# A two-layer token kernel: a new opening with plain fp32 projections on four column groups

### Which function is being tuned?

```python
# layer L0: rank-16 adapters, one pair (A, B) per batch
Bx    = einsum('bnr', x, B0[id0])                 # r = 16
c     = einsum('bnr,bor->bno', Bx, A0[id0])
H     = c @ W0.T + b0
z     = c @ A                                     # 32 columns
# routing: only odd tokens are anchors
H_s   = H[:, 1::2, :8]
d_s   = einsum('bar,er->bae', z[:, 1::2], LiMEs)
logits = 0.5 * H_s / max|H_s| + 0.5 * d_s / max|d_s|     # maxima over everything
probs  = softmax(logits)
w      = probs * sigmoid((probs - second_best(probs)) / 0.5)
w      = w / (sum(w) + 1e-9)
p_mix  = repeat(w, 2, axis=1) @ LiMEs
x1     = x + H + ((z * p_mix) @ Bmat) * 0.5
# layer L1: base product plus a rank-16 adapter, then int8
y   = x1 @ Wb.T + bb + (x1 @ A1[id1].T) @ B1[id1].T
a_s = max|y| / 127 per token;  a = round(y / a_s)
out = x1 + (a @ W8.T) * a_s * ws
```

### What was edited?

Only the odd tiles are projected in the opening, in plain fp32 without a split, eight 128x32 weight blocks on four column groups of 32 output partitions. Sixteen of the 32 columns are those of `B0`, the other sixteen those of `A1`. `W0`, laid out in halves, is loaded right behind the odd tiles, and `x` of the odd tiles 2 to 7 is loaded again later with its batch. The even tile of a batch, its factors and its mixing are computed inside the products of the batch before. Layer 2's low-rank columns are no longer a product of `x1`: they come from `x` (the sixteen ridden columns), from the coefficients `c_raw` of the update, and from a small matrix `q`, which is made once in the opening from `A1`, `Bmat`, `b0` and `u` (the product of `W0` and `A0`, now also transposed, L824's successor). The staged weights of layer 2 (`wst`) have five places instead of four, and their loads no longer wait for the splits of `A1` and `B1`.

```diff
+            def project(b, bank, first, piece):
                 for k in range(KC):
-                    last = nc.tensor.matmul(acc[i % 2][0:HR, 0:2 * P], bt[:, k, b, :],
-                                            xs[:, i % 2, k, :, :].rearrange("p c n -> p (c n)"), start=(k == 0), stop=(k == KC - 1))
+                    g = k % CG
+                    last = nc.tensor.matmul(bank[g * 2 * RK:(g + 1) * 2 * RK, first:first + P], bt[:, k, b, :], piece[:, k, :],
+                                            start=(k < CG), stop=(k >= CG))
+            def project_even(b):
+                x_arrived(pe, b)
+                wait_from(pe, x1_made, 4 * (b - 1) + 3)
+                project(b, g_fac(b), 3 * P, xr[b % 3][:, 0, :, :]).then_inc(bxe_done, 1)
+            def low_rank(b):
+                pe.wait_ge(bxe_read, b + 1)
+                nc.tensor.matmul(g_fac(b)[:, 0:P], pz[:, b, :], bx_e[:, b % 2, :], start=True, stop=True)
+                nc.tensor.matmul(g_fac(b)[:, P:2 * P], pz[:, b, :], bx_o[:, b, :], start=True, stop=True)
+            def mixing(b):
+                pe.wait_ge(wtm_ready, b + 1)
+                nc.tensor.matmul(g_fac(b)[:, 2 * P:3 * P], lrep[:, :], wt_m[:, b % 2, :], start=True, stop=True
+                                 ).then_inc(zc_done, 1)
...
+            for i in range(KH):
+                u_part(i)
+            low_rank(0)
+            u_part(KH)
+            u_part(KH + 1)
+            turn_u(0)
+            u_part(KH + 2)
+            u_part(KH + 3)
             pe.wait_ge(gate_ready, 1)
-            nc.tensor.transpose(pT[0:NB * NE, 0:P], gate[:, :, :].rearrange("p b e -> p (b e)"), ident[:, :]).then_inc(wt_done, 1)
...
+            mixing(0)
+            turn_u(1)
+            pe.wait_ge(ut_copied, 2)
             pe.wait_ge(wt_copied, 1)
-            for b in range(5):
-                factors(b)
-                u_part(3 + b)
-            for b in range(5, NB):
-                factors(b)
+            for k in range(KC):
+                last = nc.tensor.matmul(pH[:, P:2 * P], u_t[:, k, :], a1_all(k), start=(k == 0), stop=(k == KC - 1))
+            last.then_inc(qu_done, 1)
...
-            def lora_a(t):
-                for half in range(2):
-                    pe.wait_ge(x1_low, split_order(t, half))
-                    for k in range(half * KH, (half + 1) * KH):
-                        last = nc.tensor.matmul(pH[0:HR, 0:2 * P], a1[:, k, b, :],
-                                                x1h[:, t % 3, k, :, :].rearrange("p c n -> p (c n)"),
-                                                start=(k == 0), stop=(k == KC - 1))
+            def lora_a(b):
+                nc.tensor.matmul(pH[:, 0:2 * P], q[:, b, :], c_raw[:, b % 2, :, :].rearrange("p j n -> p (j n)"), start=True, stop=False)
+                nc.tensor.matmul(pH[:, 0:P], sel[:, :], bx_e[:, b % 2, :], start=False, stop=False)
+                nc.tensor.matmul(pH[:, P:2 * P], sel[:, :], bx_o[:, b, :], start=False, stop=True).then_inc(h_done, 1)
...
                 product(t, 0, range(0, 2))
                 if b >= 1:
                     transpose_a(t - 1)
-                product(t, 0, range(2, KC))
+                product(t, 0, range(2, 4))
+                if b < LAST:
+                    project_even(b + 1)
+                product(t, 0, range(4, KC))
                 lora_b(t, 0)
                 bank_free(t, 1)
-                product(t, 1, range(KC))
+                product(t, 1, range(0, 4))
+                if b < LAST:
+                    low_rank(b + 1)
+                    mixing(b + 1)
+                product(t, 1, range(4, KC))
                 lora_b(t, 1)
-                lora_a(t + 1)
...
                 transpose_a(t)
+                if b < LAST:
+                    lora_a(b + 1)
```

More of the change, by code:

```diff
@@ L26 @@
 NL = NM + NE
[L27 to L31, removed]
+CG = 4
+XST = 6
+WST = 5
 WARM_UP = 28
@@ L82, in ffn_kernel @@
[L82 to L92, removed]
@@ L124, in ffn_kernel @@
-        e16 = at("e16", small + 3.1875, [HR, RK])
+        bt = at("bt", 164, [P, KC, NB, 2 * RK])
+        c1 = at("c1", 172, [P, 2, 2 * P], F32R)
+        c_raw = at("c_raw", 174, [P, 2, 2, P])
+        quant = at("quant", 176, [P, D])
+        scaled = at("scaled", 180, [P, 2, HALF])
+        a_bf = at("a_bf", 184, [P, D], BF16)
+        as_s = at("as_s", 186, [P, 2, 2, P])
+        bx_o = at("bx_o", 188, [P, NB, P])
+        bx_e = at("bx_e", 192, [P, 2, P])
+        pz = at("pz", 193, [P, NB, P])
@@ new lines, in ffn_kernel @@
+        q = at("q", 197, [P, NB, P])
+        ht = at("ht", 201, [P, 2, 2 * P], F32R)
+        pt_s = at("pt_s", 203, [P, 2, P])
+        lrep = at("lrep", 204, [NB * NE, P])
+        wt_s = at("wt_s", 204.5, [NB * NE, P])
+        wt_m = at("wt_m", 205, [NB * NE, 2, P])
+        ident = at("ident", 206, [P, P])
+        sel = at("sel", 206.5, [P, P])
+        ident_bf = at("ident_bf", 207, [P, P], BF16)
+        small = 207.25
+        ws_t = at("ws_t", small, [P, KC])
+        a_scale = at("a_scale", small + 0.03125, [P, NT])
@@ new lines, in ffn_kernel @@
+        a_inv = at("a_inv", small + 0.09375, [P, NT])
+        mag2 = at("mag2", small + 0.15625, [P, NT, 2])
+        mag = at("mag", small + 0.28125, [P, NT])
+        marks = at("marks", small + 0.34375, [P, 4])
+        bmask = at("bmask", small + 0.375, [P, NE])
+        xst = at("xst", 0, [P, XST, KC, P])
+        b0_raw = at("b0_raw", 24, [P, NA0, KC, RK])
+        a0_raw = at("a0_raw", 28, [P, NA0, KC, RK])
+        a1_raw = at("a1_raw", 32, [P, NB, KC, RK])
+        b1_raw = at("b1_raw", 36, [P, D])
@@ new lines, in ffn_kernel @@
+        sp_in = at("sp_in", 40, [RZ + 2, D])
+        sp_hi = at("sp_hi", 44, [RZ + 2, D], F32R)
+        sp_lo = at("sp_lo", 48, [RZ + 2, D], F32R)
+        p_t = at("p_t", 52, [NM, NB, CG, 2 * RK])
+        m1 = at("m1", 56, [P, KC, NM])
+        pl = at("pl", 57.5, [P, NB, 2 * NE])
+        rt = at("rt", 58, [P, KC, 2 * RZ])
+        hs = at("hs", 60, [P, NB, NE])
+        logit = at("logit", 60.25, [P, NB, NE])
+        prob = at("prob", 60.5, [P, NB, NE])
+        gate = at("gate", 60.75, [P, NB, NE])
@@ new lines, in ffn_kernel @@
+        top8 = at("top8", 61, [P, NB, NE])
+        expand = at("expand", 61.25, [NM, NL])
+        amax = at("amax", 61.5, [P, 2])
+        gmax = at("gmax", 61.53125, [P, 2])
+        ginv = at("ginv", 61.5625, [P, 2])
+        stat = at("stat", 61.59375, [P, NB])
+        b0_bc = at("b0_bc", 61.625, [P, NE])
+        part = at("part", 61.65625, [P, 4], I32)
+        iota8 = at("iota8", 61.6875, [P, NE], I32)
+        iota8_f = at("iota8_f", 61.71875, [P, NE])
+        id0_sb = at("id0_sb", 61.75, [1, NB], I32)
@@ L125, in ffn_kernel @@
+        id1_sb = at("id1_sb", 61.78125, [1, NB], I32)
+        e32 = at("e32", 62, [P, 2 * RK])
+        a0_s = at("a0_s", 64, [P, KC, NB, RK])
+        u_raw = at("u_raw", 68, [P, D])
+        u_t = at("u_t", 72, [P, KC, P])
+        qu_s = at("qu_s", 76, [P, P])
+        w0_t = at("w0_t", 104, [P, 2, KC, HALF])
+        w8_raw = at("w8_raw", 96, [P, KC, D // 4], I32)
+        wst = [at(f"wst{s}", kb, [P, 2, HALF]) for s, kb in enumerate((176, 180, 184, 96, 100))]
         bias_g, ones_g = marks[:, 0:1], marks[:, 1:2]
-        a1_rows = a1_raw[:, :, :, :].rearrange("p b k r -> p k b r")
@@ L178, in wait_from, with odd_piece, x_arrived, low_ready @@
                 engine.wait_ge(semaphore, count)
[L180 to L184, removed]
+        def odd_piece(b):
+            return xr[b][:, 1, :, :] if b < 2 else xst[:, b - 2, :, :]
+        def x_arrived(engine, b):
+            if b < 2:
+                engine.wait_ge(xo_in[b], 16)
+                engine.wait_ge(xe_in[b], 16)
+            else:
+                engine.wait_ge(xm_in[b % 3], 16 * ((b - 2) // 3 + 1))
         def split_order(t, half):
+            if t < 2:
+                return 2 * t + half + 1
             return (t // 2) * 4 + half * 2 + t % 2 + 1
+        def low_ready(engine, t, half):
+            if t == 0:
+                engine.wait_ge(x1_first, half + 1)
+            else:
+                engine.wait_ge(x1_low, split_order(t, half) - 2)
         LAST = NB - 1
-        g_use = lambda b, c: NB + 4 * b + c
-        acc_use = lambda b, m: PIECES + 4 * b + m
+        g_fac = lambda b: pG[5 * b % 2]
+        g_upd = lambda b, c: pG[(5 * b + 1 + c) % 2]
+        acc_use = lambda b, m: 4 * b + m
         block = ctx.enter_context(nc.Block())
@@ L203, in _ @@
             sp.dma_start(b0_raw[:, :, :, :], B0).then_inc(b0_in, 16)
[L204 to L209, removed]
-            def load_x(b):
-                sp.dma_start(xr[b % 3][:, :, :, :], x[b]).then_inc(xm_in[b % 3], 16)
-            def load_wb(i):
+            for b in range(4):
+                sp.dma_start(odd_piece(b), x[b, :, 1]).then_inc(xo_in[b], 16)
+            sp.dma_start(a0_raw[:, :, :, :], A0).then_inc(a0_in, 16)
+            for b in range(4, NB):
```

(250 more changed lines are left out.)

496 lines of the change are left out of this document (167 added, 329 removed).

### Where does the old version spend its time?

How to read it: one execution, slowest core, us unless ns; L and a number is a source line. 1 busy time by engine, 2 the same in 40 slices (tenths; PEclk the granted TensorE clock), 3 DMA queues, 4 the chain that set the end, 5 groups by cost and what they waited for, 6 DMA issues and landing times.

```text
span 394.6 us, 5381 instructions
## 1 busy us (share of the span) xinstructions
PE 345.8 (88%) x2045; PEld 278.3 (71%) x2045; DVE 175.6 (45%) x363; ACT 101.6 (26%) x182; POOL 121.7 (31%) x121
## 2 busy tenths in 40 slices
PE   6367546993598989999999999999999999999994
PEld 5245433442487878888888888888888888888883
DVE  4548695126644334351534435063434515343253
ACT  2434330126433231330413132032313113231111
POOL 5570082000716500620242072025206302520234
PEclk9568755997599999999999999999999999999999
DMA  7997976401653030045006203500630360050005
GB/s 236 331 295 231 284 297 159 96 0 20 213 210 130 0 62 0 2 85 190 0 14 171 91 0 57 218 2 5 163 106 2 52 221 2 1 148 0 2 15 200
DMA packets 11778, 42.51 MB, mean 108 GB/s; under 512 B 3302, under 2 KB 3430, under 8 KB 9704
## 3 DMA queue, kind: packets, MB, share of 16 engines
q1 hardware_dynamic: 9504, 39.26, 32.2%
q10 hardware_dynamic: 1480, 1.33, 1.6%
q0 software_dynamic: 768, 1.57, 1.3%
HBM read 28.64 MB, written 8.39 MB: 94 GB/s over the span
## 4 chain that ended last, share of the span: by engine, by line
PE 78%; DVE 8%; POOL 4%; issue 4%; POOLq 2%; ACTq 2%; ACT 1%; DVEq 0%
PE pY L885 15%; PE pY L887 15%; PE pY L886 15%; PE acc L926 12%; PE pY L824 4%; PE pH L874 3%; DVE xs L554 3%; PE pY L900 2%; PE pT L910 2%; PE acc L786 2%; PE pG L864 2%; PE pG L863 2%; ACTq L383 2%; POOL x1h L325 1%; POOL a_raw L294 1%
## 5 line engine op out<-in xcount | busy, mean ns | idle before, releaser
L885 PE MATMUL pY<-wb_hi,x1h 128*128 128x512 f32 x256 | 102.9, 402 | 2.6 <-DVE quant L709 2.6
L887 PE MATMUL pY<-wb_hi,x1h 128*128 128x512 f32 x256 | 100.3, 392 | 0.0
L886 PE MATMUL pY<-wb_lo,x1h 128*128 128x512 f32 x256 | 100.3, 392 | 0.0
L338 POOL TENSOR_TENSOR xr<-scaled,xr 128x512 f32<-128x512 f32 x28 | 35.5, 1289 | 168.1 <-DVE scaled L720 168.1
L697 DVE TENSOR_REDUCE mag<-pY 128x1 f32<-128x512 f32 x32 | 22.1, 692 | 123.2 <-PE pY L900 123.2
L325 POOL TENSOR_TENSOR x1h<-xr,x1h 128x512 fp32r<-128x512 f32 x32 | 42.7, 1370 | 59.7 <-ACT x1h L459 59.7
L488 ACT ACTIVATE a_bf<-quant 128x512 bf16<-128x512 f32 x32 | 19.7, 630 | 152.7 <-DVE quant L709 152.7
L885 PEld LDWEIGHTS pY<-wb_hi,x1h 128*128 128x128 f32 x256 | 48.5, 189 | 11.9 <-DVE quant L709 3.1
L887 PEld LDWEIGHTS pY<-wb_hi,x1h 128*128 128x128 f32 x256 | 48.3, 189 | 10.8
L886 PEld LDWEIGHTS pY<-wb_lo,x1h 128*128 128x128 f32 x256 | 48.5, 190 | 8.7
L926 PE MATMUL acc<-a_t,w_t 128*128 128x256 bf16 x448 | 51.3, 273 | 0.0
(11 more groups left out here) (124 smaller groups left out, 338.0 us busy)
## 6 DMA issues: line engine op xcount, KB each, us to landing
xst<-in_x_dram SPq DMA_DIRECT2D x16, 512.0 KB, 9.9
xr<-in_x_dram SPq DMA_DIRECT2D x8, 1024.0 KB, 4.9
out_dram<-xr SPq DMA_DIRECT2D x7, 1024.0 KB, 3.9
w_t<-in_W_dram SPq DMA_DIRECT2D x8, 512.0 KB, 12.0
wst<-in_Wb_dram SPq DMA_DIRECT2D x8, 512.0 KB, 5.1
lora_r<-b SPq DMA_DIRECT2D x42, 64.0 KB, 2.3
r<-ub SPq DMA_DIRECT2D x21, 64.0 KB, 2.4
w_raw<-in_W_dram SPq DMA_DIRECT2D x1, 1024.0 KB, 4.8
```

The costliest lines, as they stand in the source:

```text
L338: nc.gpsimd.tensor_tensor(view, scaled[:, mp % 2, :].rearrange("p (m j n) -> p m j n", m=2, j=2), view, ALU.add).then_inc(out_ready, 1)
L885: nc.tensor.matmul(pY[half][:, :], hi, wb_hi[:, k, cols], start=(k == 0), stop=False)
L886: nc.tensor.matmul(pY[half][:, :], hi, wb_lo[:, k, cols], start=False, stop=False)
L887: nc.tensor.matmul(pY[half][:, :], lo, wb_hi[:, k, cols], start=False, stop=False)
```

### What were the times without the change?

| what | value |
|---|---|
| median of three runs | 397.85 us |
| the profiled execution, its own time | 396.33 us |
| its span in the trace | 394.6 us |
| PE busy | 345.8 us (88%) |
| DVE busy | 175.6 us (45%) |
| ACT busy | 101.6 us (26%) |
| POOL busy | 121.7 us (31%) |
| PE busy from 0 to 60 us | 34.5 us |
| PE busy from 140 to 380 us | 240 us |
| DMA, read and written in HBM | 28.64 MB and 8.39 MB |

### Did it help?

Change in run time: +8.9%.

The changed kernel takes 432.94 us (four runs, 431.74 to 434.67) against 397.92 us before, a ratio of 1.089 (95% interval 1.0853 to 1.0927). The forecast was 374 us, faster. The profiled execution took 432.54 us, with a span of 430.8 us against 394.6 us before.

What follows compares the result with a forecast made beforehand. Waiting was taken to bound the opening up to 108.4 us, and a constantly busy TensorE the rest. The sum was 397.85 - 38 (opening) + 14 (added matmuls) = 374 us, with 361 to 388 us in 8 cases of 10.

Steps and rivals of the forecast that it cites:

- The step that failed: Main part: from the first base product on TensorE is busy all the time, so every matmul added is paid in full.
- The way in which the time was said to end on the slower side: Whole kernel: first product only at 90 us, no overlap, make_c stalling each batch by 2 us; 420 us, slower 0.05.
- The cost of the added matmuls: Main part: added matmuls less the old low-rank product, net 1.3 to 3.7 us a batch, 14 us taken for seven.
- the gain by overlap: Main part: overlapping column groups cut the added matmuls from 5.9 us to perhaps 3.5 us a batch.
- The gain of the opening: Opening: first base product starts near 70 us instead of 108.4 us, a gain of 38 us.
- The gates: Opening: gates done at 45 us, bounded by gathers, loads and the serial gate arithmetic.
- the product with `W0`: Opening: 16 instructions, some 16 us, running beside the gates and ending near 52 us.
- what stood behind it: Opening, after the product with `W0`: one batch's mixing, transposed u, q, two updates and first splits in series, about 18 us.

### Why was the prediction wrong?

**The main cause.** The change makes TensorE read `x` of the next batch in the first product of a batch, long before anything read it in the kernel before. With three buffers of `x` that load cannot start until the batch three back is summed and stored. So TensorE stands still for 8 us in each of five batches, 40.2 us in all, and then runs for some microseconds at half the clock. With the even projection fed from a tile that is already on the chip, and the matmuls and loads unchanged, the kernel took 380.6 us instead of 432.9 us, and was faster than before. With the wait alone put into the kernel before, and no work added, that kernel went from 397.0 us to 453.1 us. No run gave `x` a fourth buffer, or the even tiles a place of their own.

**The step that failed** is the one that said that TensorE is busy all the time from the first base product on, so that only added matmuls are paid there. It was read from the trace before, where TensorE is busy without a gap from 140 us on (27.4 us of 30 between 110 and 140 us). It was carried over to a program that needs a transfer earlier. From the first base product on the sum had 14 us to pay; the changed kernel took 347.0 us there against 286.2 us, 60.8 us more, and with the wait taken away 296.2 us, 10.0 us more. The time at which the store of one batch frees a buffer and the load of another lands was in the trace before (store issued at 211.22 us, load issued at 215.12 us and 4.8 us long, first use at 229.86 us, so about 10 us of slack), and was not set against the new place of the first use. The way in which the time was said to end on the slower side (a late opening, no overlap, and a stall behind the factors) was another one.

**The clock behind the wait was not in the sum at all.** After an idle stretch of 8 us the granted clock was at its lower level, 1.2 GHz (0.50 of full speed from 167 to 172 us), and the products started every 0.43 us instead of every 0.23 us until it rose to 2.4 GHz. A batch with the wait took 46.60 or 45.49 us, one without it 35.93 us: 10.7 or 9.6 us lost for 8 us of idle time. The Trainium skill, "TensorE: Matmul & The Clock Gate", in its section "HAM oscillation — how this bites in real kernels", tells of waits for DMA that put the array back to half its clock each time; the trace agrees, with 0.43 us against 0.23 us.

**The cost of the added matmuls was put somewhat too high.** The sum charged 14 us, for what is added less the low-rank product that goes. With the wait taken away it is 10.0 us from the first base product on: 4.9 us up to the end of batch 0's products, where TensorE also waits for splits and the quantisation, and 5.1 us behind it. There a full batch is 35.93 us against 34.90 us, 1.0 us more, so five full batches cost 5.1 us; batch 1 costs 1.9 us more and the end 2.0 us less. The eight fp32 projections on four column groups take 0.57 us at full clock (chain of waits of the changed kernel: start us, us, what):

```profile
122.99 0.57 PE pG L797 x16
123.56 0.43 PE pY L926
```

That is 0.07 us for one. A plain fp32 matmul of the same 128 columns but all 128 weight columns, in the same kernel, takes 0.22 us (the two low-rank factors, L815 and L816, at 95.14 and 95.36 us). The narrow weight block alone does not explain it: at the lower clock (0.50 in both stretches) eight plain fp32 matmuls with 40 weight columns and no groups took 3.61 us (L847 at 38.35 us), and the eight on four groups 1.08 us (L797 at 166.93 us). So the groups do overlap, by about three. The sum took 0.41 us for one, from matmuls with 64 weight rows, and for the gain by overlap a guess that no row gave. The first base product behind the insertion takes 0.43 us, where the others take 0.23 us; this the sum had not counted. The Trainium skill, "TensorEngine Tiling (Array Packing)", section "Key Properties", says that different tiles can load weights and multiply in parallel; the trace agrees, with 1.08 us against 3.61 us for eight.

**The gain of the opening was put too high.** The first base product was expected at 70 us, a gain of 38 us; it came at 83.8 us, a gain of 24.6 us. The gates, estimated at 45 us, were done at 57.7 us, and the product with `W0`, expected to end near 52 us, ended at 67.6 us; what stood behind it took 16.2 us, about the 18 us of the sum. Most of the miss is a load: the weights of the projections now need the rows of `A1`, and four of the eight gathers, issued by ScalarE behind its own small loads, landed at 31.2 us. With all eight issued by GpSimd (in the kernel whose even projection reads a tile already on the chip) the last landed at 18.4 us, the first base product came at 73.2 us, and the kernel took 370.8 us against 380.6 us. The estimate named gathers and loads as a bound, but it had no time for the gathers and left the queue out. The Trainium skill, "DMA: Bandwidth & Descriptors", section "Queues, rings and completion order", says that on a DMA engine a queue's descriptors are consumed in the order of its ring; the trace agrees in so far as the four gathers landed behind the loads issued before them there (256 KB at 25.2 us, the gathers from 26.7 to 31.2 us), 19 us after their issue, against about 6 us on the other queue. That it was those loads, and not the queue as such, that held them is likely but not shown.

**What was right:** that the splits, the factors of all batches and half of the projections leave the opening, and that the first product comes earlier. Without the wait the kernel runs at 0.959 of the time before, and with the gathers moved at 0.935. The forecast of 374 us is near the last, 370.8 us, but that is another kernel than the one forecast, and there too both terms are too large (35.2 us gained in the opening where the sum had 38 us, 9.7 us paid behind it where it had 14 us), in ways that cancel.

### What carries over to other kernels?

When work is moved earlier in the order of the busiest engine, look for its first use of each loaded tile, and set the new time of that use against the time at which the buffer is freed and the load lands; a busy share without idle time does not tell how much slack a load has; the times of the load and of its first use do. An idle stretch of TensorE can cost more than its length, since the products behind it may run at half the clock. And for a small gather, read how long it takes from issue to landing on the queue that it is put on: here 64 KB took 19 us on one and 6 us on the other.

### What did the runs show of the hardware?

- Shorter waits cost the clock too, though not each of them: behind each of the five idle stretches of 8 us there were products at 0.43 us. In the kernel with the projection of the even tile put half a tile later, they started every 0.23 us behind a stretch of 2.4 us (to 171.68 us; the granted clock of that whole batch was 1.00). Behind the other four, of 2.3 to 3.3 us, they ran for 2 to 3.4 us at a granted clock of 0.50 to 0.52; behind the stretch that ended at 210.80 us this began only at 212.1 us, after some products at full pace.
- Eight 128x32 fp32 matmuls of 128 columns on four column groups took 0.57 us in all at full clock, when 0.22 us is one with 128 weight columns; at the lower clock 1.08 us, against 3.61 us for eight with 40 weight columns and no groups.
- A 1 MB store of a batch took 3.9 us and the 1 MB load behind it 4.8 us, with no other load or store issued meanwhile (158.17 to 166.89 us in the changed kernel): one behind the other they are the 8.7 us for which a buffer is gone.
